# Inputs laid out ahead by numpy in a vision layer: x as one piece per partition with eighths of patches, expert weights in packed rows

### What does this kernel compute?

```python
pooled = x.reshape(64, 12, 14, 16, 14, 16).sum(axis=(3, 5))
h = einsum('bcij,ce->bije', pooled, channel_weights).reshape(64, 196, 192)
h = h + attention(layernorm(h), w_qkv, w_proj, b_proj)   # 1 + qk + qk^2/2, relu, divided by its row sum
f = layernorm(h)
top_w, top_i = top_k(softmax(f @ router_w.T), 2)         # weights divided by their sum
for e in range(8):
    w_e = sum(top_w * (top_i == e))
    out = out + w_e * (gelu(f @ w1[e] + b1[e]) @ w2[e] + b2[e])   # 192 -> 768 -> 192
return h + out
```

### What was edited?

numpy now lays x out so that one DMA moves one piece of 5376 bytes to each of 128 partitions. A partition is a channel of an image within a group of 16 (there are 48 of these in a step, so 3 groups) and an eighth of a patch; a sum runs over the 32 pixels of one eighth. A step has 14 loads and 28 sum instructions of 21 x 32 elements on 128 partitions, and seven buffers in place of four. TensorE's S1 takes the sums as weights and adds up the eighths with the mixing in the same product (6 products in place of 14 and 2, and no copy between); the matrix for it, mixg, is made in the setup. The rows of w1 and w2 are packed so that a partition takes one piece of 6144 or 4608 bytes. The setup loads two pieces of x ahead of the weights and spreads the first sums over its waits; the two lists are written anew.

```diff
...
-ROWP = IMG // 2
+EIGHTH = PATCH * PATCH // 8
+GROUPS = IPS * C // 16
+NSUM = GROUPS * NTOK
...
+THIRDS = ((0, 48), (48, 96), (96, 128))
...
-CHUNKS = 2 * IPS
-XSLOTS = 4
-CH = C // 2
+CHUNKS = 14
+XSLOTS = 7
+HALVES = 2
+SUMS = NSUM // (CHUNKS * HALVES)
...
-STEP_ALONE = """P P S1 P S2 S3 P P P P P P P P S4 P P P P S5 P P P P P P P P P P P S6.0 S6.1 S6.2 S6.3 P S7.0 P P S7.1 P P P
-    S8.0 S8.1 P P S8.2 S8.3 S10 R V.0 V.1 P V.2 V.3 S11 P P P S9 P P P P Q0 P P P P Q1 Q2 P Q3 P""".split()
+STEP_ALONE = """S1 S2 P S3 P P P P P P P P P P P P S4 S5 P P P P S6.0 S6.1 S6.2 S6.3 P S7.0 S7.1 P P S8.0 S8.1 P S8.2 S8.3
+    S10 R V.0 V.1 V.2 P V.3 S11 P S9 P Q0 Q1 Q2 P P Q3 P P""".split()
 ORDER = [
-    """P P S1 P L M2 P X0 M3 W0 S2 P N0 X1 P N1 N2 J P N3 K M4 P P S3 I M5 S4 P P P P N4 N5 W1 P P S5""".split(),
-    """M0 P S6.0 S6.1 <Y M1 P M2 X0 M3 <A S6.2 S6.3 W0 N0 X1 N1 L P P S7.0 P P N2 P P W1 N3 M4 M5""".split(),
-    """M0 P S7.1 S8.0 P P <J S8.1 M1 P <N4 P <I <Y P <N5 P M2 X0 S8.2 P S8.3 N0 <K P S10 W0 R N1 N2 L <A M3 X1 M4
-       V.0 S11 V.1 S9 P P P V.2 P Q0 V.3 P P W1 I Q1 M5 N3 N4 K Q2 P J Q3 P""".split(),
-    """M0 <A P <Y P <N5 P P P P M1 P P""".split(),
+    """S1 M2 S2 X0 M3 X1 P I N0 S3 N1 N2 L P P J K S4 S5 P P M4 W0 N3 W1 P M5 P N4 N5 P Y""".split(),
+    """M0 M1 P N0 M2 X0 M3 S6.0 S6.1 S6.2 N1 S6.3 S7.0 P N2 P X1 S7.1 P L <A N3 W0 M4 M5""".split(),
+    """M0 <J P P P <N4 S8.0 S8.1 P P <W1 S8.2 <A S8.3 S10 <K <I <Y <N5 M1 W0 M2 X0 N0 R P L M3 X1 I N1 M4 P V.0 S11
+       V.1 S9 W1 V.2 Q0 P V.3 N2 M5 Q1 Q2 Q3 P N3 N4 N5 Y P P K J P P""".split(),
+    """M0 <A P P M1 P""".split(),
 ]
-PARTS = IPS * C
+PARTS = CHUNKS * HALVES
...
-        xbuf = sb("xbuf", [ROWP, XSLOTS, CH, 2 * IMG])
-        red = sb("red", [ROWP, IPS, C, G])
-        pT = sb("pT", [IPS * C, G, G])
+        xbuf = sb("xbuf", [128, XSLOTS, HALVES, SUMS, EIGHTH])
+        red = sb("red", [128, NSUM])
+        mixg = sb("mixg", [128, GROUPS, 2 * IPS * C])
...
+        repeat = hid[0:IPS * C, 0, 0:IPS * C * 8]
...
             def load_chunk(s, k):
-                sp.dma_start(xbuf[:, k % XSLOTS],
-                             xv[bass.ds(s * IPS + k // 2, 1), :, CH * (k % 2):CH * (k % 2) + CH]
-                             .rearrange("b p c w -> p (b c) w")).then_inc(d_x[k % XSLOTS], 16)
+                sp.dma_start(xbuf[:, k % XSLOTS].rearrange("p h n w -> p (h n w)"),
+                             x[bass.ds(s * (CHUNKS * 128) + k * 128, 128)]).then_inc(d_x[k % XSLOTS], 16)
...
+            for k in range(2):
+                load_chunk(0, k)
             for dst, src in weights:
                 sp.dma_start(dst, src).then_inc(d_w, 16)
-            for k in range(XSLOTS):
+            for k in range(2, XSLOTS):
                 load_chunk(0, k)
             for k in range(CHUNKS):
-                sp.wait_ge(s_pooled, CH * (k + 1))
+                sp.wait_ge(s_pooled, HALVES * (k + 1))
                 load_chunk((k + XSLOTS) // CHUNKS, (k + XSLOTS) % CHUNKS)
...
-                for dst, src in ((w1r[:, buf, 0], w1[bass.ds(e, 1), 0:128]),
-                                 (w1r[0:KB1, buf, 1], w1[bass.ds(e, 1), 128:E]),
-                                 (w1r[KB1:128, buf, 1], w1[bass.ds(e, 1), 128:E])):
-                    sp.dma_start(dst, src.rearrange("b p f -> p (b f)")).then_inc(d_w1[buf], 16)
+                for lo, hi in THIRDS:
+                    sp.dma_start(w1r[lo:hi, buf].rearrange("p a f -> p (a f)"),
+                                 w1[bass.ds(e, 1), lo:hi].rearrange("b p f -> p (b f)")).then_inc(d_w1[buf], 16)
 
             def load_w2(j, buf, first=False):
                 e = sp.value_load(seli[0:1, buf, 0:1], min_val=0, max_val=NE - 1)
                 if not first:
                     sp.wait_ge(s_n, j * MC - 2 * MC + 3)
-                src = w2[bass.ds(e, 1)].rearrange("b (m p) f -> p (b m) f", p=128)
-                for m in range(0, MC, 2):
-                    sp.dma_start(w2r[:, buf, m:m + 2], src[:, m:m + 2]).then_inc(d_w2[buf], 16)
+                for lo, hi in THIRDS:
+                    sp.dma_start(w2r[lo:hi, buf].rearrange("p m f -> p (m f)"),
+                                 w2[bass.ds(e, 1), lo:hi].rearrange("b p f -> p (b f)")).then_inc(d_w2[buf], 16)
...
-            def S1(s):
-                act.wait_ge(s_psum1, s + 1)
-                copy(pT[:].rearrange("p i j -> p j i"),
-                     ps[0:IPS * C, 0, 0:NTOK].rearrange("p (j i) -> p j i", j=G)).then_inc(s_pT, 1)
...
+            set_wait(pe, "dve", "mix")
+            for g in range(GROUPS):
+                last = mm(ps[:, 7, g * 2 * IPS * C:(g + 1) * 2 * IPS * C], repeat[:, g * 128:(g + 1) * 128], mix,
+                          start=True, stop=True)
+            given("pe", "mixg", last)
...
             def S1(s):
 
                 pe.wait_ge(s_pooled, s * PARTS + PARTS)
-                lhs = red[:].rearrange("p i c j -> p (i c) j")
-                for jj in range(G):
-                    last = mm(ps[0:IPS * C, 0, jj * G:(jj + 1) * G], lhs[:, :, jj], const("rowsel", ROWP),
-                              start=True, stop=True)
-                last.then_inc(s_psum1, 1)
-            def S2(s):
-                pe.wait_ge(s_pT, s + 1)
                 for hf in range(2):
-                    last = mm(ps[0:TOK, 1, hf * 96:(hf + 1) * 96],
-                              pT[:, hf * G // 2:(hf + 1) * G // 2, :].rearrange("p i j -> p (i j)"), mix,
-                              start=True, stop=True)
+                    for g in range(GROUPS):
+                        o = g * NTOK + hf * TOK
+                        last = mm(ps[0:TOK, 1, hf * 96:(hf + 1) * 96], red[:, o:o + TOK], mixg[:, g],
+                                  start=g == 0, stop=g == GROUPS - 1)
                 last.then_inc(s_mix, 1)
...
             def P(s, p, first=False):
 
-                k, c = p // CH, p % CH
+                k, h = p // HALVES, p % HALVES
                 if p == 0 and not first:
-                    dve.wait_ge(s_psum1, s + 1)
-                if c == 0:
+                    dve.wait_ge(s_mix, s + 1)
+                if h == 0:
                     dve.wait_ge(d_x[k % XSLOTS], (s + 1) * (16 * CHUNKS // XSLOTS) + 16 * (k // XSLOTS) + 16)
-                V.tensor_reduce(red[:, k // 2, CH * (k % 2) + c, :],
-                                xbuf[:, k % XSLOTS, c, :].rearrange("p (r j w) -> p j r w", r=2, j=G),
-                                AX.XY, ALU.add).then_inc(s_pooled, 1)
+                V.tensor_reduce(red[:, p * SUMS:(p + 1) * SUMS], xbuf[:, k % XSLOTS, h], AX.X,
+                                ALU.add).then_inc(s_pooled, 1)
...
+            pooled = iter(range(PARTS))
+            def pool_first(n):
+                for _ in range(n):
+                    P(-1, next(pooled), first=True)
             dve.wait_ge(d_cst, 16)
+            V.tensor_copy(repeat.rearrange("p (k u) -> p k u", u=8),
+                          const("ident", IPS * C)[:, 0:IPS * C].unsqueeze(2).to_broadcast([IPS * C, IPS * C, 8]))
             V.tensor_copy(base[:], const("base"))
             V.tensor_copy(cons[:], const("base"))
             V.tensor_copy(ids[:], const("ids", TOK))
             given("dve", "copies", V.tensor_copy(tri[:], const("tri", TOK)))
+            pool_first(4)
...
+            pool_first(2)
...
+            set_wait(dve, "pe", "mixg")
+            given("dve", "mixg", V.tensor_copy(mixg[:].rearrange("p g n -> p (g n)"),
+                                               ps[:, 7, 0:GROUPS * 2 * IPS * C]))
...
+            pool_first(4)
...
+            pool_first(8)
+            left = PARTS - 18
             for h in range(HEADS):
-                for p in range(PARTS * h // HEADS, PARTS * (h + 1) // HEADS):
-                    P(-1, p, first=True)
+                pool_first(left * (h + 1) // HEADS - left * h // HEADS)
...
+        elif name == "L0_ffn_w1":
+            a = np.concatenate([a, a[:, 128:]], 1).reshape(NE, 2, 128, FF).transpose(0, 2, 1, 3).reshape(NE, 128, 2 * FF)
+        elif name == "L0_ffn_w2":
+            a = a.reshape(NE, MC, 128, E).transpose(0, 2, 1, 3).reshape(NE, 128, MC * E)
+        elif name == "x":
+            a = a.reshape(STEPS, GROUPS, 16, G, 8, 2, G, PATCH).transpose(0, 2, 4, 1, 3, 6, 5, 7)
+            a = a.reshape(STEPS, 128, CHUNKS, HALVES * SUMS * EIGHTH).transpose(0, 2, 1, 3)
+            a = a.reshape(STEPS * CHUNKS * 128, HALVES * SUMS * EIGHTH)
...
```

More of the change, by code:

```diff
@@ L84 @@
 _W = 0
-for _n, _w in (("ident", 128), ("rowsel", G), ("mixinit", 2 * IPS * C), ("spread", IPS * C), ("block", IPS * C),
+for _n, _w in (("ident", 128), ("mixinit", 2 * IPS * C), ("spread", IPS * C), ("block", IPS * C),
                ("self", 2 * NF), ("selg", 4 * NF),
@@ L102, in constants @@
     put("ident", np.eye(128), 128)
-    put("rowsel", np.arange(ROWP)[:, None] // (PATCH // 2) == np.arange(G), ROWP)
     w = IPS * C
@@ L279, in vit_layer @@
             "pool": ["zeros", "fills", "pad"],
```

(43 more changed lines are left out.)

### What does the profiler show before the change?

The page is one execution under the profiler, slowest core; times in us unless marked ns, Lnnn a source line. Parts: engine busy times, 40 slices in busy tenths (PEclk is TensorE's granted clock), DMA queues, the critical chain, the costliest instruction groups (busy, mean ns, idle before and its releaser), DMA issues.

```text
span 1803.5 us, 29066 instructions
## 1 busy us (share of the span) xinstructions
PE 1396.9 (77%) x7878; PEld 1213.1 (67%) x7878; DVE 991.8 (55%) x3625; ACT 621.6 (34%) x1161; POOL 820.4 (45%) x617
## 2 busy tenths in 40 slices
PE   5446534496969595969697969797988889999996
PEld 4335424385858585858585858586776778888885
DVE  2977677275757666557566666676563322222221
ACT  1112111243434242424242424243333434444443
POOL 0020331427272726262626363636354555666655
PEclk9975555698979898989798989898788989999998
DMA  6976767479796969696969696969563655656665
GB/s 167 241 209 178 191 182 195 124 180 223 174 227 163 238 167 234 163 235 165 231 165 235 159 239 154 247 151 249 117 170 72 184 124 131 134 126 136 143 141 104
DMA packets 232874, 318.79 MB, mean 177 GB/s; under 512 B 27173, under 2 KB 205078, under 8 KB 232790
## 3 DMA queue, kind: packets, MB, share of 16 engines
q1 hardware_dynamic: 187094, 274.97, 56.7%
q0 software_dynamic: 45696, 43.02, 15.7%
HBM read 261.19 MB, written 56.72 MB: 176 GB/s over the span
## 4 chain that ended last, share of the span: by engine, by line
PE 49%; DVE 20%; issue 13%; another core or an unknown queue 10%; POOL 3%; ACT 2%; DMA 2%; SPq 1%; DVEq 0%; POOLq 0%; ACTq 0%
PE ps L903 14%; PE ps L878 14%; DVE red L947 7%; PE ps L707 4%; PE ps L827 3%; PE ps L851 3%; PE ps L852 3%; POOL result L557 2%; PE ps L816 2%; PE ps L806 2%; PE ps L775 2%; DVE rstd L1016 2%; PE ps L794 1%; DMA result<-ys,ridx 1%
## 5 line engine op out<-in xcount | busy, mean ns | idle before, releaser
L903 PE MATMUL ps<-w2r,hid 128*128 128x192 f32 x2736 | 531.0, 342 | 94.3 <-issue 47.4
L903 PEld LDWEIGHTS ps<-w2r,hid 128*128 128x128 f32 x2736 | 475.1, 199 | 129.8 <-issue 64.4
L947 DVE TENSOR_REDUCE red<-xbuf 112x14 f32<-112x448 f32 x768 | 423.6, 609 | 87.7 <-remote 52.9
L565 POOL TENSOR_TENSOR w1l<-w1r,w1h 128x768 fp32r<-128x768 f32 x116 | 224.8, 1971 | 475.4 <-ACT w1h L665 474.5
L557 POOL DMA_INDIRECT result<-ys,ridx x228 | 354.0, 1552 | 177.8 <-issue 94.2
L547 POOL DMA_INDIRECT rows_d<-rows,sloti x256 | 246.2, 962 | 311.3 <-issue 178.8
L655 ACT ACTIVATE hid<-ps,b1s 128x512 f32<-128x512 f32 x344 | 230.0, 687 | 415.1 <-PE ps L878 170.1
L1170 DVE TENSOR_TENSOR xl<-ps,xh 128x512 fp32r<-128x512 f32 x58 | 40.1, 691 | 334.1 <-ACT xh L671 282.7
L878 PE MATMUL ps<-xh,w1h 128*128 128x512 f32 x344 | 175.5, 510 | 22.4 <-DVE xb L1181 14.2
L665 ACT CAST w1h<-w1r 128x768 fp32r<-128x768 f32 x116 | 95.9, 827 | 192.7 <-DMA w1r<-L_ffn_w 99.5
L878 PE MATMUL ps<-xl,w1h 128*128 128x512 f32 x344 | 142.7, 415 | 0.0
(11 more groups left out here) (168 smaller groups left out, 1806.4 us busy)
## 6 DMA issues: line engine op xcount, KB each, us to landing
xbuf<-x SPq DMA_DIRECT2D x128, 1176.0 KB
w2r<-L_ffn_w SPq DMA_DIRECT2D x177, 192.0 KB
xr<-rows_d SPq DMA_DIRECT2D x59, 402.0 KB
w1r<-L_ffn_w SPq DMA_DIRECT2D x59, 384.0 KB, 10.6
w1r<-L_ffn_w SPq DMA_DIRECT2D x118, 192.0 KB, 10.9
result<-h1s SPq DMA_DIRECT2D x32, 294.0 KB
rows_d<-rows,sloti POOLq DMA_INDIRECT x256
result<-ys,ridx POOLq DMA_INDIRECT x228
```

What stands on the lines that cost most here:

```text
L565: nc.gpsimd.tensor_tensor(w1l[:, :, cols], w1r[:, nb, :, cols], w1h[:, :, cols].bitcast(F32), ALU.subtract).then_inc(s_w1l, 1)
L903: last = mm(yout(n), hid[:, m % 3, cols], w2r[:, b, m, :], start=False, stop=m == MC - 1 and n % 2 == 1)
L947: V.tensor_reduce(red[:, k // 2, CH * (k % 2) + c, :], xbuf[:, k % XSLOTS, c, :].rearrange("p (r j w) -> p j r w", r=2, j=G), AX.XY, ALU.a ...
```

### How fast was the old version?

| what | before |
|---|---|
| time, median of 3 runs | 1785.64 us (1784.78 to 1790.21) |
| the profiled execution's own time, and its span | 1805.35 us, 1803.5 us |
| TensorE busy | 1396.9 us, 77% of the span |
| VectorE busy | 991.8 us, 55% |
| ScalarE, GpSimd busy | 621.6 us, 820.4 us |
| DMA: packets, bytes, mean rate | 232874, 318.79 MB, 177 GB/s |
| packets under 512 B, under 2 KB, under 8 KB (each count holds the one before) | 27173, 205078, 232790 |
| largest parts of the chain that ended last | PE 49%, DVE 20%, issue 13% |

### What did the forecast say?

TensorE was taken to set the pace in steps with tiles, one step's chain in the steps alone. Gains of 84 us (steps with tiles), 40 (steps alone) and 7 (setup) made 131 us, so 1655 us, between 1600 and 1715.

### Did it help?

The edit cost 2.1% of the run time.

The kernel became slower: 1827.58 us, median of 10 runs (1817.38 to 1837.5), beside 1791.29 us for the kernel before (10 runs; 1785.64 was the median of its first three). The ratio is 1.0208, with a 95% interval of 1.0172 to 1.0243. The profiled execution after took 1831.42 us with a span of 1829.6 us; before it was 1805.35 and 1803.5 us.

A forecast was written before the change was run, and what follows sets the result against it.

The forecast's parts named there:

- The 6.4 us a step ahead of the first product on the sums: Steps with tiles: this wait, taken as x arriving late, goes; with TensorE's work 7 of 8.4 us counted, 84 over 12 steps.
- 2 us a step of TensorE's work: Steps with tiles: about 2 us of TensorE's work go in each step, part of the 84 us over 12 steps.
- The steps alone were to give 40 us: Steps run without tiles: 6 us of the chain and about 4 us of sums at its end go, four times.
- The setup was to give 7 us: Setup, with its sums spread over waits: perhaps 7 us gained.
- The price of a sum: VectorE's sums: at most 0.91 us each, 28 at most 25.5 us, most likely about 22, where 48 cost 29.2.
- The way to a slower kernel that the forecast named: New lists put last sums just ahead of TensorE's first product: 12 us waits, more half clock, about 1840 us; slower: chance 0.05.

### Why was the prediction wrong?

The forecast was 1655 us; 1827.58 us was measured. The main cause of the slowdown is one place in the new lists: in the third of the four blocks (block 2) ScalarE's copy of the next tile's w1 (W0), which must wait for that tile's DMA, was put ahead of the gelu of the third product with w1 (M2) and the copy of the turned rows (X0). Each engine takes its list in order, so a load still on its way held up what TensorE needed next: where tiles run without a step, ScalarE stood 5.33 us in W0, and TensorE 3.14 us behind the gelu. With this one name moved back on ScalarE the kernel took 1779.8 us, 1.9% below the kernel before instead of 2.1% above. With the same name moved forward in the kernel before, that kernel became 4.5% slower. With all four blocks of the old order on the new layouts it took 1756.2 us, 2.3% below.

- **The lists got no price.** The forecast counted the layouts, the sums and the products, and treated the rewritten lists as their carrier: its sum put them at nothing without a reason. This is the step that made the kernel slower. The four new blocks cost 71 us (1827.6 against 1756.2). ScalarE's wait for w1 was in the kernel before already, 48.8 us in eleven steps, at a place where less hung on it.
- **The 6.4 us a step ahead of the first product on the sums were to go, as x arriving late.** This step failed too: with the four old blocks in place of the new ones the kernel still took 1756.2 us, above the forecast's range. The sums did wait for x before (39.0 us in eleven steps), and that wait is gone. But TensorE's wait stayed: 62.1 us before, 66.4 after, and 62.2 with the old order on the new layouts. In place of late x it is VectorE's own work: at 685 us after, VectorE makes eight sums, 6.17 us, right ahead of that product. The forecast took the wait that ended last on VectorE for the one that set TensorE's. Together with 2 us a step of TensorE's work this part was counted as 84 us over twelve steps; the steps with tiles gave 20 us over eleven with the old order (992.8 to 972.7), and with the new one cost 28.
- **The steps alone were to give 40 us; they gave 14.3.** Two things were misread. What was taken as the copy between S1 and S2 was in part TensorE's signal arriving late: the chain shows 4.49 us of "issue" in the third step, and the signal that the copy waited for came 3.9 us behind the end of S1's products. And a chain made shorter ahead of the row scatters leaves their length: with eight scatters more a step, a step alone took 11 to 12 us more. While the first step's scatters run, the chain of the kernel after waits 20.20 us for an unnamed source, where that of the kernel before waited 15.04.
- **The setup was to give 7 us; it gave 10.8** (68.65 to 57.89). The size was close; no run takes apart what gave it.
- **The price of a sum was right**: about 22 us for 28, estimated; measured 242.2 us of VectorE for 308 sums, which is 22.0 us for 28 (one alone takes 0.839 us).
- **The way to a slower kernel that the forecast named** had the lists as its cause and a near time, 1840 us, but by another wait: 12 us in place of 6.4 ahead of the first product on the sums. That wait stayed at 6 us (66.4 in eleven steps), so the time came near by chance.

"DMA: Bandwidth & Descriptors" of the Trainium skill, section "Rules for kernel authors", says: "Issue the DMA early, do compute, wait on its semaphore late". The runs agree on the last part: with the wait for the same load put later the ratio fell by 0.0395. Issuing the load earlier was not tried.

In the eleven steps with tiles W0's own wait for w1 is only 6.4 us, and moving it still gave 17.6 us (1021.2 to 1003.6). The rows show most of that: W0 waits for M2's products as well and then takes 0.83 us, so the gelu of M2 started 0.9 to 2.7 us behind these products, 13.0 us in eleven steps, and 0.04 us behind them with W0 moved back; TensorE's wait for gelus ahead of its products with w2 fell from 22.4 to 9.5 us. The other 5 us are not explained.

What stays open: the kernel with W0 moved back is still 8 us (by the ratios) to 24 us (by the medians) above the one with the whole old order, and the intervals of the two ratios overlap. In the two profiled executions that lies in the steps with tiles, 91.2 against 88.4 us. Neither block 0 nor X1's place gives it when put back alone.

### What carries over to other kernels?

A new layout that comes with a new order is two changes: price each by itself, and run the layout in the old order first. On an engine that works in order, a wait for a DMA belongs behind everything that another engine waits for; look for such a wait in the rows of before, read it against the rows of what ends it, and ask what the new list puts behind it. Before a wait is booked as gain, find what the releaser did until then: late data and an engine's own queue of work look alike in the idle column.

### What did the runs show of the hardware?

While GpSimd issues its row scatters, many of TensorE's signals reach the others late. The trace records when a semaphore is raised: outside such bursts a product's signal comes 0.01 us (median) behind the product's end. In the bursts of row scatters and the adds behind them it came 4.2 us late by the median before (15.2 us at most), and 5 to 7 us after, by how signals are paired with products (17.2 us at most). With eight scatters more a step it came up to 27.5 us late. The signals of VectorE and ScalarE came 0.01 us late by the median, in the bursts too.

One burst after, GpSimd's timeline, first, last scatter and last add:

```profile
685.61 1.01 POOL L548 DMA_INDIRECT rows_d<-rows,sloti  x1 [5.17 <-DVE sloti L1133]
...
704.59 0.96 POOL L548 DMA_INDIRECT rows_d<-rows,sloti  x1 [0.30 <-issue]
...
712.04 1.54 POOL L558 DMA_INDIRECT result<-ys,ridx  x1 [0.30 <-issue]
```

ScalarE in it:

```profile
684.89 0.69 ACT L651 ACTIVATE hid<-ps,b1s 128x512 f32<-128x512 f32 x1 [0.48 <-PE ps L872]
703.82 0.69 ACT L651 ACTIVATE hid<-ps,b1s 128x512 f32<-128x512 f32 x1 [18.24 <-remote]
710.86 0.58 ACT L667 CAST xh<-ps 128x512 fp32r<-128x512 f32 x1 [6.36 <-remote]
```

TensorE in it:

```profile
695.08 0.39 PE L872 MATMUL ps<-xb,w1l 128*128 128x512 f32 x1
695.31 0.60 PE L703 MATMUL ps<-cst,xr 128*128 128x128 f32 x4
...
696.68 0.40 PE L872 MATMUL ps<-xb,w1l 128*128 128x512 f32 x1
704.56 1.12 PE L703 MATMUL ps<-cst,xr 128*128 128x128 f32 x4 [7.48 <-issue]
```

M2's products end at 695.5 us and their gelu starts at 703.82; X0's end at 695.9 and their copy starts at 710.86. These waits bear "remote" or "issue", since no work is seen in them. The last step loads no x, and in its burst of scatters signals come up to 17.2 us late all the same, so the loads of x do not do it; in bursts of the four adds alone, between the tiles without a step, they come 0.01 us late. What in the chip holds them is not shown.

"Perfetto Trace Analysis" of the Trainium skill, section "Tensor Engine Instruction (MATMUL, LD_WEIGHTS)", says that a product's end in the profile is computed and that its signal goes out only once PSUM has acknowledged the writes. The trace agrees in that the two come apart here, by up to 17.2 us.
